# Pair products of two slots back, called right behind the Gram product of a round

### What is the reference?

```python
x = layer_norm(dense_t @ Wd.T, gd, bd)
y = layer_norm(jnp.einsum('bnd,ed->bne', sparse_t, Ws), gs, bs)   # 26 gathered rows
y = jnp.einsum('bne,pn->bep', y, Wsi)                             # mixed to 32 rows
y = layer_norm(y, gsi, bsi)
T = jnp.concatenate([x[:, None, :], jnp.swapaxes(y, 1, 2)], axis=1)
Z = jnp.einsum('bnd,bmd->bnm', T, T)                              # pair products
out = layer_norm(Z[:, TRIL_I, TRIL_J] @ Wl.T, gl, bl) * mask
h = relu(concat([out, r_dense_t]) @ W_top1 + b_top1)
y = relu(h @ W_top2 + b_top2) @ W_top3
```

### What does the change do?

The call of dots(i-2) moves within PE's list of a round, from the end of the round to the place behind project(i-1, 1), in front of the layer piece and the mix. No instruction is added or taken away, and the lists of the other engines, the waits and the written-out last round stay as they are.

```diff
                 quad(i)
                 if i >= 1:
                     project(i - 1, 1)
+                if i >= 2:
+                    dots(i - 2)
                 if i == 3:
                     top_dense(3)
                 if i in (4, 5):
...
                 if i in (10, 14):
                     top_2_early(i // 4 - 2, range(2, 4))
-                if i >= 2:
-                    dots(i - 2)
 
             last = SLOTS - 1
             turn(last)
```

### What does the profiler show before the change?

One profiled execution on the slowest core, in us unless ns is written; L12 is line 12 of the kernel. 1 busy time (PEld: TensorE's weight loads), 2 busy tenths in 40 slices (PEclk: granted clock), 3 DMA queues, 4 the chain that ended last, 5 costly groups with the idle time before them and its releaser, 6 DMA issues.

```text
span 188.6 us, 4178 instructions
## 1 busy us (share of the span) xinstructions
PE 146.2 (77%) x1644; PEld 95.6 (51%) x1644; DVE 99.6 (53%) x192; ACT 89.5 (47%) x225; POOL 101.7 (54%) x113
## 2 busy tenths in 40 slices
PE   0495596949677976488869776898685899979995
PEld 0343544434444543345547655455655575447674
DVE  2491937684907882857084837452838458541001
ACT  3623153554522666664554536435744556551351
POOL 4877574767774487676485775776667720000000
PEclk9999579999969999999999999999999999999999
DMA  5813141417211014431010155111101640025000
GB/s 146 278 23 83 21 132 21 131 26 259 75 30 21 10 28 127 78 56 21 17 28 14 31 143 82 31 33 21 27 18 33 154 67 3 3 88 90 4 3 0
DMA packets 20260, 11.58 MB, mean 61 GB/s; under 512 B 12945, under 2 KB 17681, under 8 KB 20242
## 3 DMA queue, kind: packets, MB, share of 16 engines
q1 hardware_dynamic: 16226, 7.83, 15.5%
q0 software_dynamic: 3328, 3.41, 9.4%
q10 hardware_dynamic: 688, 0.08, 0.3%
HBM read 9.15 MB, written 2.16 MB: 60 GB/s over the span
## 4 chain that ended last, share of the span: by engine, by line
PE 42%; POOL 20%; DMA 11%; DVE 10%; issue 9%; ACT 5%; POOLq 1%; SPq 0%; DVEq 0%; ACTq 0%
POOL e_rows L373 20%; DMA e_rows<-table_dram,rows_sb 7%; PE mix_ps L440 7%; PE o_ps L488 7%; PE quad_ps L451 5%; PE proj_ps L474 4%; PE dots_ps L465 3%; DVE e_unit L910 3%; DVE e_prod L882 3%; DVE var_n L885 3%; PE turn_ps L432 2%; PE o_ps L403 2%; PE dots_ps L396 2%; DMA z_dram<-z_mine 2%; PE o_turn_ps L403 2%
## 5 line engine op out<-in xcount | busy, mean ns | idle before, releaser
L373 POOL DMA_INDIRECT e_rows<-table_dram,rows_sb x104 | 100.9, 970 | 49.9 <-issue 27.7
L440 PE MATMUL mix_ps<-mixw_sb,e_unit 128*128 128x192 f32 (+4 forms) x128 | 23.0, 325 | 17.0 <-DVE e_unit L910 17.0
L440 PEld LDWEIGHTS mix_ps<-mixw_sb,e_unit 128*128 128x128 f32 x128 | 20.0, 199 | 25.7 <-DVE e_unit L910 25.7
L882 DVE TENSOR_TENSOR e_prod<-quad_ps,e_rows 128x384 f32<-128x384 f32 (+1 forms) x16 | 9.5, 591 | 42.3 <-PE quad_ps L451 42.3
L474 PE MATMUL proj_ps<-f_sb,proj_w 128*128 128x512 f32 x60 | 31.6, 609 | 0.0
L873 DVE TENSOR_REDUCE var_p<-y_sq 128x16 f32<-128x512 f32 x32 | 20.5, 677 | 1.6 <-ACT y_sq L665 1.6
L680 ACT COPY f_sb<-mix_ps 64x512 f32<-64x512 f32 x32 | 18.5, 578 | 4.5 <-PE mix_ps L440 4.1
L665 ACT ACTIVATE y_sq<-proj_ps 128x512 f32<-128x512 f32 x30 | 17.7, 588 | 4.8 <-PE proj_ps L474 4.5
L451 PEld LDWEIGHTS quad_ps<-gram,e_cols 128*128 128x128 f32 x104 | 13.7, 198 | 11.8 <-ACT e_cols L673 11.3
L897 DVE TENSOR_TENSOR feats<-proj_ps,rstd_p 128x512 f32<-128x512 f32 x30 | 19.3, 686 | 0.6
L432 PE MATMUL turn_ps<-small_sb,e_rows 128*128 128x128 f32 x52 | 9.5, 298 | 12.9 <-DMA e_rows<-table_dram,rows_sb 12.7
(11 more groups left out here) (142 smaller groups left out, 171.6 us busy)
## 6 DMA issues: line engine op xcount, KB each, us to landing
z_dram<-z_mine SPq DMA_DIRECT2D x4, 512.0 KB, 3.2
e_rows<-table_dram,rows_sb POOLq DMA_INDIRECT x104, 2.5
w_sb<-w_dram SPq DMA_DIRECT2D x2, 512.0 KB, 6.1
wl_sb<-wl_dram SPq DMA_DIRECT2D x2, 512.0 KB, 3.4
w_sb<-w_dram SPq DMA_DIRECT2D x1, 768.0 KB, 4.2
dense_sb<-dense_t_dram SPq DMA_DIRECT2D x1, 512.0 KB, 4.7
wl_sb<-wl_dram SPq DMA_DIRECT2D x1, 256.0 KB, 2.7
z_pairs<-z_dram SPq DMA_DIRECT2D x4, 64.0 KB, 2.1
```

Source lines behind the costliest of these rows:

```text
L373: pool.indirect_dma_start(out=e_rows[:, chunk, t, D * ab:D * (ab + 1)], out_offset=None, in_=table, in_offset=bass.IndirectOffsetOnAxis(ap ...
L440: mm = pe.matmul(mix_ps[:, PR * at:PR * (at + number)], e_unit[:, t, :], mixw_sb[:, t, lo:lo + number, :].rearrange("k b p -> k (b p)"), s ...
```

### How fast was the old version?

| what | value |
|---|---|
| runs of the kernel before | 191.07, 195.44, 197.3 us (median 195.44) |
| profiled execution | 190.45 us |
| its span, first to last instruction | 188.6 us |
| mean granted TensorE clock over the span | 0.973 |
| PE busy | 146.2 us, 77% |
| POOL busy | 101.7 us, 54% |

### What was predicted before the run?

No engine is full; a loop of waits bounds the kernel. 7.8 + 8.6 + 0.9 - 8.8 - 0.9 = 7.6 us gained, taken from a mean of 193.57, gives 186.0 us, range 180.5 to 191.0.

### Did it help?

Change in run time: -4.6%.

The changed kernel takes 184.29 us (median of ten runs, 180.78 to 191.71) beside 192.73 us for the kernel before (ten runs on the same chip, 190.26 to 197.3). Some executions of either kernel took longer, most of them under a lower mean granted clock; the ratios, their 95% intervals and the medians of the table further down leave those out. The ratio is 0.954 [0.947, 0.961], faster. The forecast was 186.0, in a range of 180.5 to 191.0. The profiled execution took 180.66 us (span 178.8) against 190.45 (188.6): 9.8 us less, where the sum said 7.6.

A forecast was written before the change was run, and what follows sets the result against it.

The forecast's parts named there:

- Term 1: PE's wait before the mix: it hides dots, so rounds 4 to 14 lose 0.71 us each, 7.8 us gained.
- Term 2: POOL's gathers, released earlier by dots: turns stop waiting for rows, 8.6 us gained, and turn(4) moves by 0.9 us.
- Term 3: ACT's list of a round: its late e_cols hold up PE's shorter rounds, 8.8 us given back, bounds 0 and 12.
- Term 4: z transfer of chunk 2 before the last mix: slack used up, PE waits 0.9 us, bounds 0 and 2.5.
- falls in more places than one: PE's clock in the profile after: falling in several places would show the forecast wrong; no size counted.
- The fall at turn(4): Clock fall after PE idled 2.87 us before turn(4): may vanish with a shorter wait, 1.5 us more gain, not counted.
- a fall near quad(7): Possible new clock fall behind about 2.8 us of wait before quad(7): 1.5 us less gain, not counted.
- POOL as the only bound: Rival: ACT's lateness hidden, POOL's 78 gathers run without pause; 11.1 us gained, 179.35 on the profile; chance 0.12.
- Turns half eaten by transfers: Rival: gathers and z pieces stretch each other at turns 7, 11, 15, costing 4.5 us; gain 3.1; chance 0.16.
- No gain, by dots waiting for feats: Rival: moved dots waits for feats in front of the mix, round no shorter; 190.45 to 189.5; chance 0.05.
- Slower, by falls at the e_cols waits: Rival: new waits before quad make the clock fall five times, costing 10.5 us; 193.35 on the profile; chance 0.05.

The follow-up runs named there:

- e2_hide: Against the kernel before: dots in its new place, but POOL released only at the end of the round; 189.18 us beside 192.73.
- e7_gain: Against e4_zearly: gain_wl cut into single pieces and moved, with save_moment_w, to where ACT waits; 177.28 us, 0.926 of the kernel before.
- e6_again: The changed kernel run once more, nothing altered; 182.18 us, 0.948 of the kernel before.
- e4_zearly: Against the changed kernel: ACT calls save_z ahead of the root for the projection, not behind the layers' work; 179.73 us.
- e9_start: Against e7_gain: POOL's two early pauses, before the gathers of slots 2 and 3, taken out; 175.54 us, 0.910 of the kernel before.
- each half alone: Two kernels against the one before (192.73 us): only POOL's release made early, 186.69 us; only dots' place changed, release kept late, 189.18 us.
- e8_double: Against the changed kernel: the products of dots run twice in rounds 4 to 14; 191.91 us, 1.005 of the kernel before.

### Why was the prediction right?

The direction, the two gains and the engine that comes next were as forecast; several sizes, and the places where the clock fell, were not.

**Term 1 (7.8 us): right.** Of the fourteen waits before the mix, 17.0 us, five with 6.7 are left (forecast some 8), and dots has no wait of its own. With dots in its new place and the release kept late (e2_hide) the wait is 7.5 us, so it is the place that empties it. From the start of quad to the start of the mix it takes 0.30 us more than before in round 7, 0.22 in round 11 and 0.19 in round 5, and at most 0.1 more in the other rounds that ran at full clock, where the forecast counted 0.1 at most and charged none.

**Term 2 (8.6 and 0.9 us): right in kind, some tenths too high.** POOL's wait for dots fell from 15.8 to 4.3 (under 4 was forecast, a small miss), the turns' for rows from 12.7 to 3.9 (under 5). Behind turn(4) only turn(6) still waits for rows, 0.57 us, where none was expected. POOL's gather for slot 4 comes after its usual 0.30 and no longer after 1.20, which is the 0.9. The last gather was issued at 140.07 (forecast 142), and the last turn stands at 142.95 (145.5), 10.9 us earlier than before, not 8.4.

**Term 3 (8.8 us given back): the mechanism right, the size too high by 1.7.** The rounds named did wait for e_cols, as the forecast worked out from ACT's rows. Against before, PE waits 1.36 us more in round 6 (2.3 forecast), 1.77 and 0.97 in round 7 (2.8), 0.85 in round 8 (0.6), 1.37 in round 12 (1.2), and 0.74 in all others (1.9): 7.1 us. Part of it stood elsewhere: 0.97 us in round 7, and 0.30 and 0.29 in rounds 10 and 14, are project's wait for feats: norm_p, which writes them, must have read its half of proj_ps before the next projection may write there. The forecast doesn't name that wait. e7_gain shows the cause itself: with gain_wl and save_z out of e_cols' way, quad waits for e_cols 2.7 us instead of 6.7. The waits for e_cols repeat in the second profiled execution, e6_again: 1.44, 1.75, 1.37 and 1.25 us in rounds 6, 7, 8 and 12.

**Term 4 (0.9 us): the wait right, its size in part luck.** Linear waited 0.91 us for z in front of the last mix, and not in rounds 7 and 11. In e4_zearly, which saves z earlier, it does not wait. The terms behind the 0.9 were all off and made up for each other: slot 11 was saved 8.2 us earlier (144.77 to 136.60), not 5.9; the last turn came 10.9 earlier, not 8.4; and the last piece, issued at 144.56, let linear start at 147.77, 3.2 us later, not 2.3. In e6_again the same wait is 1.91 us, and the clock falls behind it (0.74 from 150 to 155 us).

**The clock: missed in its places.** The forecast named falls in more places than one as a sign of being wrong, and there were two from round 3 on. The fall at turn(4) went, as was thought possible. These are windows of the changed kernel (columns as in the earlier trace rows): round 3, turn(4), and the two halves of round 6 with the start of round 7.

```profile
42.00:47.00 5.00, 5.00 (x64) 2.86 (x64) 1.38 (x4) 1.71 (x4) 3.78 (x5) 0.66 0.81 286
51.86:56.56 4.70, 4.70 (x82) 2.90 (x82) 2.28 (x5) 2.60 (x7) 3.75 (x4) 1.00 0.15 28
...
67.00:72.00 5.00, 3.64 (x12) 2.31 (x13) 0.94 (x2) 3.12 (x6) 3.78 (x5) 0.77 0.46 119
72.00:77.00 5.00, 4.03 (x79) 2.45 (x77) 4.14 (x8) 3.16 (x9) 3.17 (x4) 0.88 0.46 74
```

A fall moved to round 3, where turn(3) waits 2.20 us, and is not seen to cost anything there, since turn(4) still waits 0.61 us for rows behind it. Another came in round 6: quad took 1.65 us and project 1.92, against 0.94 and 1.02 in round 7, 1.6 us together. The forecast put a fall near quad(7), behind 2.8 us of idle time, and drew the line between 2.06 and 2.87. Neither holds. Here the clock was lost behind 2.20 us in round 3 and behind 0.57 and 1.36 us, with a turn and a project between, in round 6; in e2_hide turn(4) came behind 2.71 us and the clock stayed at 1.00 (53.44 to 57.00). And the changed kernel itself, run again as e6_again, had nearly the same two waits in round 6 and kept the clock at 1.00 (66.86 to 72.00):

```profile
66.86 0.55 PE L432 MATMUL turn_ps<-small_sb,e_rows 128*128 128x128 f32 x3 [0.49 <-DMA e_rows<-table_dram,rows_sb]
...
69.71 0.94 PE L451 MATMUL quad_ps<-gram,e_cols 128*128 128x128 f32 x6 [1.44 <-ACT e_cols L673]
70.48 1.02 PE L474 MATMUL proj_ps<-f_sb,proj_w 128*128 128x512 f32 x2
```

In e4_zearly the fall stood at quad(7) instead (0.79 from 75 to 80 us). So the order of the work with waits of this length does not by itself bring a fall in round 6; what decides it stays open. The Trainium skill (TensorE: Matmul & The Clock Gate, Part 1) has the array's clock halved after idle time and restored by work. The falls shown here stand behind waits of PE, which agrees; that nearly equal waits brought none in e6_again is the measurement to go by.

**The sum.** From turn(4) to the last turn the profiled execution lost 100.60 - 91.09 = 9.51 us. Of that, 1.6 are the vanished fall (turn(4) to e_prod: 4.12 before, 54.39 - 51.86 = 2.53 after), so 7.9 stand against the forecast's 7.8 + 8.6 - 8.8 = 7.6. They agree because Term 3 was 1.7 too high while the new fall in round 6, counted at nothing, cost 1.6. That is luck: in e6_again, which has no fall there, the same stretch took 142.21 - 51.85 = 90.36 us, 10.24 less than before, of which 8.6 stand against the 7.6. The other 1.4 of the last turn's 10.9 us lie ahead of turn(4): the 0.9 of slot 4, 0.3 by which POOL reached slot 4 sooner, which the change does not explain, and 0.2 in the rest. With the 0.9 for z and 0.2 of the tail off, 9.8 are left. The forecast of 186.0 itself lies 1.7 us above the measured 184.29: half because the mean of four executions, 193.57, was taken as the base where the median of ten is 192.73, and half because the medians differ by 8.4 us and not by 7.6.

**The rivals.** POOL as the only bound did not happen here, for the reason given against it: it took e7_gain and e9_start to bring it about, at 177.07 and 174.87 us in their profiled executions where the rival had 179.35. Turns half eaten by transfers did not show: the longest landing of a gather was 5.3 us (5.2 before), and turns 7, 11 and 15 waited for no rows; in e6_again turn(7) did, for 1.03 us. No gain, by dots waiting for feats, did not happen: dots has no such wait. Slower, by falls at the e_cols waits, came once, in round 6, not in five rounds, and in e6_again not even there.

### What carries over to other kernels?

When work is moved into a wait, two accounts must be made: which wait it fills, and which engine its earlier end sets free; each half alone moved its own wait here and no other. Then look, round by round, at the list of the engine that comes next (here ACT's), take the lateness from rows that touch each other, and reorder that list: save_z, gain_wl and save_moment_w moved into gaps were worth another 5 us. Close the account of the bounding engine, waits and busy time together, before a cause is believed, and read a second profiled execution of the same kernel before a small term is called right.

### What did the runs show of the hardware?

The same program with nearly the same waits kept the clock in one execution and lost it in another: in round 6, behind 0.57 and 1.36 us it was 0.77 and then 0.88 (windows above), behind 0.49 and 1.44 us in e6_again it was 1.00. A single wait of 2.20 us was followed by a fall and one of 2.71 us (e2_hide) was not. So a fall seen in one trace is not fixed by the order of the work, and what fixes its place stays open. And the same 128 small products took 1.30 us in round 6 and 2.17 in round 7 of e8_double, with idle time in other rounds that the trace puts down to issue; the cause stays open too.
